# Patch embedding of the next batch as two stacked fp32r matmuls in place of one fp32 matmul

**Trace summary.** How to read it: one execution, slowest core, us unless ns; L and a number is a source line. 1 busy time by engine, 2 the same in 40 slices (tenths; PEclk the granted TensorE clock), 3 DMA queues, 4 the chain that set the end, 5 groups by cost and what they waited for, 6 DMA issues and landing times.

```text
span 1260.0 us, 27356 instructions
## 1 busy us (share of the span) xinstructions
PE 1168.3 (93%) x8062; PEld 1112.9 (88%) x8062; DVE 986.7 (78%) x2574; ACT 486.0 (39%) x988; POOL 559.8 (44%) x1009
## 2 busy tenths in 40 slices
PE   7789999999999999999999993899998989999997
PEld 6689989999899999999999992898898988989887
DVE  4758878788778788788787654798989888898986
ACT  2334434434343343343443332543434434354341
POOL 3324333443334343343334332555564747465564
PEclk8689989999999999999999996999999999999999
DMA  5000000000000000000000002202032120203000
GB/s 148 1 1 1 2 1 0 1 1 0 1 0 0 1 0 0 1 0 0 1 1 0 1 2 83 89 22 90 25 86 66 58 86 25 86 25 98 13 24 24
DMA packets 38842, 33.58 MB, mean 27 GB/s; under 512 B 12195, under 2 KB 34419, under 8 KB 38771
## 3 DMA queue, kind: packets, MB, share of 16 engines
q1 hardware_dynamic: 38771, 32.86, 8.6%
HBM read 23.83 MB, written 9.02 MB: 26 GB/s over the span
## 4 chain that ended last, share of the span: by engine, by line
PE 51%; DVE 27%; issue 11%; POOL 3%; ACT 3%; DVEq 2%; DMA 1%; SPq 1%; ACTq 0%; POOLq 0%
PE ps L1217 18%; PE ps L1146 16%; PE ps L1357 9%; PE ps L1086 5%; DVE x2s L975 3%; DVE h_lo L1053 3%; DVE xn L747 3%; DVE yb L965 3%; DVE h_hi L1046 2%; PE ps L1151 2%; POOL rs L515 2%; ACT PT_hi L596 1%; DVE PT_lo L873 1%; DVE w_lo L916 1%; DVE zs L832 1%
## 5 line engine op out<-in xcount | busy, mean ns | idle before, releaser
L1217 PE MATMUL ps<-V_hi,PT_hi 128*128 (+5 forms) x648 | 188.3, 291 | 0.0
L1217 PE MATMUL ps<-V_lo,PT_hi 128*128 (+5 forms) x648 | 186.2, 287 | 0.0
L1217 PE MATMUL ps<-V_hi,PT_lo 128*128 (+5 forms) x648 | 185.8, 287 | 0.0
L658 ACT ACTIVATE gel<-ps,b_cur 128x384 f32<-128x384 f32 (+1 forms) x192 | 106.6, 564 | 204.6 <-PE ps L1146 141.9
L1357 PE MATMUL ps<-w_hi,h_hi 128*128 (+3 forms) x576 | 175.0, 304 | 3.4
L569 ACT ACTIVATE probs<-ps,smax 128x1101 f32<-128x1101 f32 (+1 forms) x72 | 85.0, 1180 | 212.5 <-DVE smax L807 212.5
L1357 PE MATMUL ps<-w_lo,h_hi 128*128 (+3 forms) x576 | 162.4, 282 | 0.0
L1357 PE MATMUL ps<-w_hi,h_lo 128*128 (+3 forms) x576 | 162.3, 282 | 0.0
L1146 PE MATMUL ps<-xT_hi,G_hi 128*128 (+3 forms) x432 | 149.8, 347 | 1.3 <-DVE G_lo L792 1.3
L1146 PE MATMUL ps<-xT_lo,G_hi 128*128 (+3 forms) x432 | 143.5, 332 | 0.0
L1146 PE MATMUL ps<-xT_hi,G_lo 128*128 (+3 forms) x432 | 143.3, 332 | 0.0
(11 more groups left out here) (182 smaller groups left out, 3035.1 us busy)
## 6 DMA issues: line engine op xcount, KB each, us to landing
w_raw<-in_L_ffn_W SPq DMA_DIRECT2D x32, 512.0 KB, 5.3
out<-ob SPq DMA_DIRECT2D x64, 128.0 KB, 1.7
b_raw<-in_L_ffn_b SPq DMA_DIRECT2D x16, 128.0 KB, 4.6
img<-in_x SPq DMA_DIRECT2D x2, 784.0 KB, 5.3
posb<-in_L_tok_pos SPq DMA_DIRECT2D x1, 1024.0 KB, 8.9
Z<-in_txt SPq DMA_DIRECT2D x1, 616.0 KB
out<-ob SPq DMA_DIRECT2D x8, 77.0 KB
wq_sb<-in_L_attn_Wq SPq DMA_DIRECT2D x1, 256.0 KB, 6.2
```

Source lines behind the costliest of these rows:

```text
L658: act.activation(gel[:, f % 4, 0:w], ps[:, f % 4, 0:w], ACT.Gelu, bias=b1_cur[:, f:f + 1]).then_inc(gelu_done, 1)
L1217: m = pe.matmul(ps[0:r, OB, 0:D], PT[0:kr, kt, 0:r], v_at(V, b, kt, kr), start=(n == 0), stop=(n == 3 * NT - 1))
```

**Timings so far.**

- median of 3 runs: 1264.29 us
- lowest, highest: 1257.73, 1264.83 us
- the profiled execution: span: 1260.0 us
- mean granted TensorE clock: 0.967
- TensorE busy: 1168.3 us (93%)
- VectorE busy: 986.7 us (78%)
- ScalarE busy: 486.0 us (39%)
- GpSimd busy: 559.8 us (44%)
- chain that ended last, by engine: TensorE 51%, VectorE 27%, issue 11%

**Reference program.**

```python
patches = x.reshape(B, n, p, n, p).transpose(0, 1, 3, 2, 4).reshape(B, n * n, p * p)   # p = 7, n = 32
h = jnp.einsum('bnd,ed->bne', patches, W) + b + pos          # (8, 1024, 256)
h = jnp.concatenate([h, txt], axis=1)                        # (8, 1101, 256)
h = h + attention(_layernorm(h))    # softmax(q k^T / 16) v, output projection
h = h + ffn(_layernorm(h))          # mean-token router, top 2 of 8 experts, gelu, layer norm
```

**Patch.** The patches and the embedding weights are split too. ScalarE's copy into partitions 0 to 48 of `pst` now rounds to fp32r and is the high part; a new VectorE subtraction in each stage, behind the three `PT_lo` of the first tile, writes the low part to partitions 64 to 112. The high weights stand on both groups of partitions, with zeros between, so one fp32r matmul over 113 partitions gives (high + low patches) x high weights; a second over 49 partitions adds high patches x low weights. TensorE waits for the low part before the first of the stage's embeddings. The weights are split once at the start, by three VectorE operations, and GpSimd zeroes the two stacked tiles. To make room, `x2t` is gone: GpSimd normalizes `zs` in place and adds that to the token sum, and VectorE waits for that addition before it writes `zs` again.

```diff
+            pool.memset(zs[:], 0.0).then_inc(acc_done, 2)
+            pool.memset(pst[:].bitcast(F32), 0.0).then_inc(c_stack, 1)
+            pool.memset(wt_hi[:].bitcast(F32), 0.0).then_inc(c_stack, 1)
...
-                pool.tensor_scalar(x2t[0:r, :], zs[0:r, k, :], rs2[0:r, j:j + 1], nm2[0:r, j:j + 1],
+                pool.tensor_scalar(zs[0:r, k, :], zs[0:r, k, :], rs2[0:r, j:j + 1], nm2[0:r, j:j + 1],
                                    ALU.mult, ALU.add).then_inc(x2_done, 1)
...
-                pool.tensor_tensor(a, a, x2t[0:r, :], ALU.add).then_inc(acc_done, 1)
+                pool.tensor_tensor(a, a, zs[0:r, k, :], ALU.add).then_inc(acc_done, 1)
...
             def stage_patches(b, c):
-                act.activation(pst[:, 0:n], patches(b, c * CW, n), ACT.Copy).then_inc(pst_ready, 1)
+                act.activation(pst[0:PD, 0:n], patches(b, c * CW, n), ACT.Copy).then_inc(pst_hi, 1)
...
+            link(dve.tensor_copy(wt_hi[0:PD, :], wtT[:]))
+            link(dve.tensor_copy(wt_hi[HALF:HALF + PD, :], wtT[:]))
+            link(dve.tensor_tensor(wt_lo[:], wtT[:], wt_hi[0:PD, :].bitcast(F32), ALU.subtract))
...
+            def low_patches(b, c):
+                n = width(c) - NTXT if c == NC - 1 else CW
+                dve.wait_ge(pst_hi, (b - 1) * NC + c + 1)
+                dve.tensor_tensor(pst[HALF:HALF + PD, 0:n], patches(b, c * CW, n), pst[0:PD, 0:n].bitcast(F32), ALU.subtract
+                                  ).then_inc(pst_lo, 1)
...
             def finish(b, c, j):
-                dve.wait_ge(x2_done, 2 + t - (T > 0))
+                dve.wait_ge(acc_done, 2 + t - (T > 0))
...
                     mask_sum(b, c, j)
                     if j == 0:
+                        if has_next:
+                            low_patches(b + 1, c)
                         shift(b, c, 1)
...
             def embed(c, j, bank):
-                m = pe.matmul(ps[:, bank, 0:D], pst[:, j * P:(j + 1) * P], wtT[:], start=True, stop=True)
+                pe.matmul(ps[:, bank, 0:D], pst[0:HALF + PD, j * P:(j + 1) * P], wt_hi[0:HALF + PD, :], start=True, stop=False)
+                m = pe.matmul(ps[:, bank, 0:D], pst[0:PD, j * P:(j + 1) * P], wt_lo[:], start=False, stop=True)
                 m.then_inc(h_ready, 1)
...
                 scores_of(b, c, 1)
                 if has_next:
-                    pe.wait_ge(pst_ready, b * NC + c + 1)
+                    pe.wait_ge(pst_lo, b * NC + c + 1)
                     embed(c, 0, AUX)
                     pe.wait_ge(t_lo, NC * t + 1)
                     embed(c, 1, T0)
```

More of the change, by code:

```diff
@@ L55 @@
 NHA = 3
+HALF = 64
 NPG = 2 * SIDE // 4
@@ L101, in build @@
         bt_row = sb("bt_row", [P, D], F32, wl)
+        wtT = sb("wtT", [PD, D], F32, wl)
         wl.close()
@@ L118, in build @@
         posb = sb("posb", [P, NIT, D], F32, ph)
-        wtT = sb("wtT", [PD, D], F32, ph)
-        pst = sb("pst", [PD, CW], F32, ph)
+        pst = sb("pst", [P, CW], F32R, ph)
+        wt_hi = sb("wt_hi", [P, D], F32R, ph)
+        wt_lo = sb("wt_lo", [PD, D], F32R, ph)
         st1 = sb("st1", [P, TC, 6], F32, ph)
@@ L130, in build @@
         zs = sb("zs", [P, 2, D], F32, ph)
-        x2t = sb("x2t", [P, D], F32, ph)
         smax = sb("smax", [P, TC, 6], F32, ph)
@@ L190, in build @@
         c_zero = sem("c_zero")
+        c_stack = sem("c_stack")
         su_pe = sem("su_pe")
@@ L201, in build @@
         pt_odd = sem("pt_odd")
-        pst_ready = sem("pst_ready")
+        pst_hi = sem("pst_hi")
+        pst_lo = sem("pst_lo")
         h_ready = sem("h_ready")
@@ L416, in _ @@
             pool.memset(mv1[:], 0.0).then_inc(c_zero, 1)
-            pool.memset(x2t[:], 0.0).then_inc(x2_done, 2)
             pool.memset(acc[:], 0.0).then_inc(c_zero, 1)
+            pool.memset(zs[:], 0.0).then_inc(acc_done, 2)
+            pool.memset(pst[:].bitcast(F32), 0.0).then_inc(c_stack, 1)
+            pool.memset(wt_hi[:].bitcast(F32), 0.0).then_inc(c_stack, 1)
             for X in (xT_hi, xT_lo):
@@ L462, in ln2_sum @@
                 pool.tensor_copy(nmr2[0:r, bass.ds(t, 1)], nm2[0:r, j:j + 1]).then_inc(kept2, 1)
-                pool.tensor_scalar(x2t[0:r, :], zs[0:r, k, :], rs2[0:r, j:j + 1], nm2[0:r, j:j + 1],
+                pool.tensor_scalar(zs[0:r, k, :], zs[0:r, k, :], rs2[0:r, j:j + 1], nm2[0:r, j:j + 1],
                                    ALU.mult, ALU.add).then_inc(x2_done, 1)
-                wait_apart(pool, x2_done, 2 + t + 1)
+                wait_apart(pool, x2_done, t + 1)
                 a = acc[0:r, bass.ds(b, 1), :].rearrange("p o d -> p (o d)")
-                pool.tensor_tensor(a, a, x2t[0:r, :], ALU.add).then_inc(acc_done, 1)
+                pool.tensor_tensor(a, a, zs[0:r, k, :], ALU.add).then_inc(acc_done, 1)
             pool.wait_ge(c_zero, 9)
@@ L582, in _ @@
             act.wait_ge(c_zero, 9)
+            act.wait_ge(c_stack, 2)
             act.wait_ge(pt_even, NPG // 2)
@@ L698, in _ @@
             dve.tensor_copy(wtT[:], ps[0:PD, 5, 0:D]).then_inc(su_wtt, 1)
+            dve.wait_ge(c_stack, 2)
+            dve.wait_ge(su_wtt, 1)
+            link(dve.tensor_copy(wt_hi[0:PD, :], wtT[:]))
+            link(dve.tensor_copy(wt_hi[HALF:HALF + PD, :], wtT[:]))
+            link(dve.tensor_tensor(wt_lo[:], wtT[:], wt_hi[0:PD, :].bitcast(F32), ALU.subtract))
             dve.wait_ge(su_pe, 3)
@@ L1302, in body @@
                 elif c == NC - 1:
-                    pe.wait_ge(acc_done, (NB - 1) * NT)
+                    pe.wait_ge(acc_done, 2 + (NB - 1) * NT)
                     for e in range(NB - 1):
@@ L1314, in _ @@
             turn_x2(0, 0, 1)
-            pe.wait_ge(acc_done, NB * NT)
+            pe.wait_ge(acc_done, 2 + NB * NT)
             sum_tokens(NB - 1).then_inc(r_pe, 1)
```

**Estimate beforehand.** The prediction took TensorE as the limit where the change acts: about 11 us saved in 15 stages, 7 to 10 us given back in six, net 1 to 4 us off 1264, so 1260 us, range 1252 to 1268.

**After the run.** Run time went up by 2.8%.

| | before | after |
|---|---|---|
| median | 1262.6 us (4 runs) | 1296.39 us (4 runs, 1295.08 to 1296.79) |
| ratio | | 1.0278, 95% interval 1.025 to 1.0306 |
| profiled execution: span | 1260.0 us | 1295.0 us |
| mean granted TensorE clock | 0.967 | 0.954 |

The account below looks back on a forecast made before the run.

Parts of the forecast that it names:

- The pace of the new matmuls: Embeddings of 15 stages: two fp32r matmuls make 0.25 us a tile against 0.50; with the type-change term, about 11 us saved.
- the change of type: Embeddings in 15 stages: perhaps 0.1 us more saved per stage where the matmul type changes, 15 x 0.1.
- The stages after the turn: Six first stages after the loop's turn: embeddings wait for the subtraction, attention begins 1.2 to 1.7 us later, 7 to 10 us lost.
- A longer pause won't better: Attention after the turn: its poorer pace, 4.44 us for 24 steps against 2.98, would not improve; no size given.
- The gap for the subtraction in the other 15 stages: VectorE in 15 stages: PT_lo has long ended when TensorE reaches the embedding, so the subtraction fits into that gap.
- The start: Set-up: two memsets and three small VectorE operations are hidden behind loads and TensorE's own work.
- GpSimd's later release of the sum's buffer: GpSimd's token sum: the buffer's later release has microseconds to spare.
- The rival named in the prediction: VectorE has no gap in other stages either: 21 subtractions of 0.5 us on top, 1270 us; chance of slower 0.06.

**Why the prediction was wrong.**

Forecast was 1260 us, a small gain; measured were 1296.39 us against 1262.6, 2.8% slower. Two causes stand behind it, and they meet in the six stages after the loop's turn (the first stage of each later batch), where 30 of the 35 us between the two profiled executions lie. There all embedding matmuls now stand behind a VectorE subtraction, so that TensorE waits 4.3 us in one piece and its clock is low behind that. And the embedding matmuls alternate between 113 and 49 partitions, where each change costs TensorE about 0.19 us at the high clock, so that the new pair is dearer than the fp32 matmul it replaces. With the wait alone, one fp32 matmul a tile behind it, the kernel took 1287.47 us, 26.6 above the 1260.86 that the kernel before took beside it; the pair adds another 8.9. With the second matmul widened to 113 partitions alone it took 1264.26 us, with the subtraction moved ahead alone 1275.01, with both 1246.62: gains of 32.1, 21.4 and 49.8 us on the changed kernel, so the two nearly add up.

**The pace of the new matmuls: the first step that failed.** The prediction took 0.12 us for an fp32r matmul, from the attention's matmuls of the same 256 columns, and made that 0.25 us a tile against 0.50, in all 11 us saved in the 15 stages away from the turn. The price was right for neighbours with the same partitions: with the second matmul widened and the subtraction ahead, the attention in those stages began, counted from the last score, 0.87 us sooner with three tiles and 0.68 with two, 8 x 0.87 + 7 x 0.68 = 11.7 us. It was wrong for the pair as built: the trace after shows starts 0.31 us apart, 0.62 us a tile, and the 15 stages lost 4.5 us instead. What the new matmuls share with those the price was read from is columns and type; what they don't is the partitions, 113 and 49 in turn, against 128 or 77 throughout. Steps from 128 to 77 and from 113 to 128 cost nothing (0.12 us); those between 49 and either 113 or 128 do. Two runs settle that it is the change: the same matmuls grouped, wide ones first, took 1280.14 us, 16.3 less for the same instructions with fewer changes; both narrowed to 49 partitions, they stood 0.12 us apart. In the trace of before the hint stood in the 0.26 us between the last score and the first embedding and the 0.31 between the last embedding matmul and the attention, which the prediction put down to the change of type. The type isn't it: fp32r matmuls over 49 partitions start 0.26 us behind the last score too, those over 113 at 0.17. The Trainium skill, page TensorEngine Tiling (Array Packing), Key Properties, says that changing the tiling mode, not just the tile, drains TensorE, and its Performance Considerations have row tiling for contractions of up to 64. If a matmul over 49 partitions counts as that, it pays a drain next to one over 113; the runs agree, with 0.31 us where every matmul changes and 0.12 without. That the number of partitions sets such a mode, no run here shows by itself.

**The stages after the turn: right in kind, a third of the size or less.** This is the second step that failed, and the larger in us. The prediction said that no tile may start before the subtraction there, and priced it at 1.2 to 1.7 us in six stages, 7 to 10 us (its own terms, an end at 342.2 and 0.75 to 1.3 us of matmuls against an attention at 341.87, give 1.1 to 1.6). Measured was 4.14 us each until the attention begins, and 0.85 us more in the attention: 30 us. The terms: the subtraction ended 4.58 us behind the last score, not 3.65, since VectorE paused 0.61 us ahead of a small operation on `smax` between PT_lo and the subtraction, and that operation stood in line too; and the six matmuls took 3.06 us in five of the six stages, not 0.75 to 1.3, because they alternated and ran at the low clock, 0.51 us apart. Before, TensorE had done one tile inside its wait and waited at most 1.4 us at a time; now it stood for 4.3 us in one piece. The granted clock over one such stage was 0.73, against 0.79 over one before. "A longer pause won't better" it, said the prediction, and gave that no price. With one fp32 matmul a tile behind the same wait, the attention began 7.51 us behind the last score, nearly as late as with the pair: most of the loss needs only the wait.

**The gap for the subtraction in the other 15 stages: nearly right.** PT_lo, the low parts of the first tile's transposed probabilities, had not long ended there, as the prediction said, but only some 0.5 us before the last score started (369.77 against 370.28), and the subtraction takes 0.55 us with three tiles. With fp32 matmuls behind it the attention began 1.75 us after the last score in the three-tile stages, as before, and 1.41 against 1.32 in the two-tile stages. With the pair it held TensorE up a little: moved ahead, the subtraction gave back 0.15 us a stage with three tiles and 0.28 with two, about 3 of the 4.5 us that these stages lost.

**The start: said to be hidden; its price stays open.** One of the three new VectorE operations took 4.48 us in place of about 0.7, and the last operation of the set-up ended at 30.8 us in place of 28.0; 1.1 us of that stood there before the first new operation, with the copy of the output weights at 19.51 in place of 18.45. The batch loop's first embedding came at 80.54 us, 3.8 later than before. But six more kernels whose set-up has the same operations (two of them with one memset more) reached it between 75.55 and 81.18 us, in one execution each, two of them before the 76.78 of the kernel before. So the 3.8 us are no measure of what the change costs there.

**GpSimd's later release of the sum's buffer: right.** With both edits in, this part of the change stayed, and the kernel was 1.0% faster than before.

The rival named in the prediction, that VectorE has no gap in any stage and the 21 subtractions come on top (1270 us), was not what happened either: 15 of the 21 stages hid them but for 0.1 to 0.3 us.

**What to carry to other kernels.**

Price a matmul from rows whose neighbours have the same number of partitions, not only the same columns and type: here 49 next to 113 or 128 cost time and 77 next to 128 did not, and widening the second matmul with zeros from 49 to 113 partitions cost nothing that shows and gave back 32 us of 1296. Before one instruction is made to wait for another engine, look where that engine is latest, and place its new work ahead of what the waiting engine could do beside it: moving one 0.55 us operation in front of three others was worth 21 us at the old pace of the matmuls and 18 at the new. A long single pause of TensorE cost twice here, once as a wait and once as low clock behind it.

**What the runs showed of the hardware.**

**A VectorE copy took 4.48 us beside a GpSimd operation.** The start of the changed kernel, GpSimd and VectorE:

```profile
20.63 0.68 DVE L708 CAST wt_hi<-wtT 49x256 fp32r<-49x256 f32 x1
...
21.14 4.54 POOL L439 TENSOR_TENSOR posb<-posb,bt_row 128x2048 f32<-128x2048 f32 x1
21.34 4.48 DVE L709 CAST wt_hi<-wtT 49x256 fp32r<-49x256 f32 x1
25.86 0.42 DVE L710 TENSOR_TENSOR wt_lo<-wtT,wt_hi 49x256 fp32r<-49x256 f32 x1
```

The cast ends 0.14 us behind GpSimd's operation. In the kernel with only the subtraction moved the same cast began at 19.48, before GpSimd's operation (20.04), and took 0.73 us; the next operation, a subtraction with two inputs in SBUF, began behind it and took 4.61 us, against 0.42 here. VectorE's operations on PSUM beside the same GpSimd operation in the kernel before took their usual 0.69 us. The Trainium skill, page SBUF — State Buffer, section "SBUF: two separate sides", says that VectorE and GpSimd share one port pair as an exclusive lock, held for the whole instruction; the trace agrees, with 4.48 us for a copy whose twin took 0.68.

**The clock.** With the second matmul widened, the wait after the turn was as long as in the changed kernel, 4.2 to 4.5 us, but in five of the six stages its first embeddings still ran at the high level of 2.4 GHz, 0.12 us apart, and the pace fell to that of 1.2 GHz, 0.21 us, some 0.6 to 0.8 us behind the end of the wait; the six took 0.81 to 0.99 us there, and 1.45 in the one stage that began low. In the changed kernel five of the six stages began at the low level, with 0.51 us between starts. So after a pause of the same length the clock fell sooner in one kernel and later in the other; why, these runs don't separate, and some of the 32 us that the widened matmul gave back came by this way.

**Left open.** What VectorE's 0.61 to 0.77 us ahead of its small operation after the turn are: the profile names no releaser. The pause stands in each kernel with the subtraction behind PT_lo, and with both edits in a shorter one, 0.21 to 0.47 us, stands ahead of the third PT_lo instead; both end 2.1 to 2.4 us after VectorE's first operation behind the turn. Why the time to the first embedding differs by up to 5.6 us between kernels with the same set-up operations. And the 2.9 us by which the profiled feed-forward part was shorter after the change: one execution each, and no part of the change acts there; the other kernels lie between the two or up to 0.3 us beyond.
